# Cross-attention with a quantised feed-forward layer: one more sum with 256-column products, an earlier drain, and narrower dummy products at the head

**Trace summary.** How to read it: one execution, slowest core, us unless ns; L and a number is a source line. 1 busy time by engine, 2 the same in 40 slices (tenths; PEclk the granted TensorE clock), 3 DMA queues, 4 the chain that set the end, 5 groups by cost and what they waited for, 6 DMA issues and landing times.

```text
span 66.2 us, 1638 instructions; the slowest of 8 cores (64.4 to 66.2 us)
## 1 busy us (share of the span) xinstructions
PE 59.2 (89%) x445; PEld 45.4 (69%) x445; DVE 41.1 (62%) x113; ACT 35.2 (53%) x58; POOL 32.6 (49%) x44
## 2 busy tenths in 40 slices
PE   0999779999999999999999967999999899999640
PEld 0332468449896767887888836898988669959520
DVE  2033278198896969396898889834317118857740
ACT  0800026954999999898989997030313082326010
POOL 4844400991009989999989960004891003070000
PEclk9999985599999999999999999999999999999999
DMA  0596999999849997999999989999800000000000
GB/s 0 142 244 178 235 319 356 283 333 230 171 100 59 288 121 166 247 249 241 243 232 243 53 182 275 240 237 245 181 7 0 0 0 0 0 0 10 0 0 17
DMA packets 26792, 10.14 MB, mean 153 GB/s; under 512 B 25329, under 2 KB 25632, under 8 KB 26784
## 3 DMA queue, kind: packets, MB, share of 16 engines
q1 hardware_dynamic: 26640, 9.78, 72.1%
q10 hardware_dynamic: 144, 0.27, 1.2%
HBM read 3.72 MB, written 0.03 MB: 57 GB/s over the span
## 4 chain that ended last, share of the span: by engine, by line
PE 76%; DVE 7%; issue 5%; DMA 5%; ACT 2%; POOL 1%; DVEq 0%; ACTq 0%; POOLq 0%
PE scores L930 8%; PE attn L1060 6%; PE scores L931 6%; PE scores L932 6%; PE scores L944 5%; DMA xin<-in_x 5%; PE attn L969 4%; PE side L930 3%; PE side L932 3%; PE side L931 3%; PE side L1033 3%; PE scores L1052 3%; PE scores L1072 3%; PE attn L1088 3%; PE scores L1022 3%
## 5 line engine op out<-in xcount | busy, mean ns | idle before, releaser
L436 POOL TENSOR_TENSOR p_lo<-probs,p_hi 128x1501 f16<-128x1501 f32 x5 | 14.9, 2973 | 5.3 <-ACT p_hi L527 5.3
L519 ACT ACTIVATE probs<-scores,exp_bias 128x1501 f32<-128x1501 f32 x7 | 10.6, 1517 | 1.0 <-DVE exp_bias L684 0.9
L527 ACT CAST p_hi<-probs 128x1501 f16<-128x1501 f32 x7 | 10.1, 1446 | 0.5
L677 DVE TENSOR_REDUCE neg_max<-scores 128x1 f32<-128x1501 f32 x5 | 8.6, 1721 | 2.8 <-PE scores L932 2.8
L930 PE MATMUL scores<-ctxT_hi,qk_hi 128*128 128x512 f32 (+1 forms) x18 | 8.0, 447 | 0.0
L1060 PE MATMUL attn<-ones 128*128 128x128 f32 x56 | 7.0, 280 | 0.0
L931 PE MATMUL scores<-ctxT_lo,qk_hi 128*128 128x512 f32 (+1 forms) x18 | 7.0, 390 | 0.0
L1064 PE MATMUL scores<-dense 128*128 128x512 bf16 x14 | 5.6, 567 | 1.6 <-DVE dense L769 1.6
L932 PE MATMUL scores<-ctxT_hi,qk_lo 128*128 128x512 f32 (+1 forms) x18 | 6.9, 386 | 0.0
L1060 PEld LDWEIGHTS attn<-ones 128*128 128x128 f32 x56 | 6.5, 192 | 0.5 <-issue 0.5
L552 ACT COPY values<-scores 128x56 f32<-128x56 f32 (+1 forms) x6 | 1.3, 221 | 10.2 <-PE scores L1022 10.2
(11 more groups left out here) (170 smaller groups left out, 134.9 us busy)
## 6 DMA issues: line engine op xcount, KB each, us to landing
ffn<-in_ffn SPq DMA_DIRECT2D x1, 768.0 KB, 9.7
wk<-in_wk SPq DMA_DIRECT2D x2, 256.0 KB, 5.4
ctxT<-in_ctxT SPq DMA_DIRECT2D x2, 256.0 KB, 5.8
wv<-in_wv SPq DMA_DIRECT2D x1, 512.0 KB, 10.4
wo<-in_wo SPq DMA_DIRECT2D x1, 512.0 KB, 11.3
wq<-in_wq ACTq DMA_DIRECT2D x1, 260.0 KB, 3.9
wq<-in_wq SPq DMA_DIRECT2D x1, 256.0 KB, 7.1
ctxT<-in_ctxT SPq DMA_DIRECT2D x1, 239.0 KB, 6.9
```

The costliest lines, as they stand in the source:

```text
L436: pool.tensor_tensor(p_lo[:, t % PARTS, 0:COLS], probs[:, t % PROBS, :], p_hi[:, t % PARTS, 0:COLS], ALU.subtract).then_inc(p_lo_ready[t], 1)
L519: nc.scalar.activation(probs[:, t % PROBS, :], tile_scores(t), ACT.Exp, bias=exp_bias[:, t:t + 1], accum_out=row_sum[:, t:t + 1]).then_inc ...
L527: nc.scalar.copy(p_hi[:, t % PARTS, 0:COLS], probs[:, t % PROBS, :]).then_inc(p_hi_ready[t], 1)
L677: dve.tensor_reduce(neg_max[:, t:t + 1], tile_scores(t), AX.X, ALU.max, negate=True).then_inc(maximum_found, 1)
```

**Timings so far.**

| what | us |
|---|---|
| time, median of 3 runs | 68.31 (67.84 to 69.57) |
| the profiled execution's own time | 67.83 |
| its span, slowest core (core 7) | 66.2 |
| spans of cores 0 to 7 | 64.9, 65.9, 64.8, 65.1, 64.4, 65.9, 64.6, 66.2 |
| mean granted TensorE clock of cores 0 to 7 | 1.000, 0.995, 1.000, 0.988, 0.998, 1.000, 0.990, 0.974 |
| core 7, 10 to 13 us: granted TensorE clock | 0.51 |
| core 7, 40 to 55 us: TensorE busy | 14.61 |
| core 7, tile 3's sum: start of the first product, end of the last | 40.63, 42.61 |
| core 7, tile 5's sum: the same | 46.68, 48.69 |
| core 7, tile 5's sum: drained by one multiplication | 0.29, from 48.96 |

**Computes.**

```python
# per batch element: x is 56x128, the context 1500x128; 16 heads of 64
xn = stable_layernorm(_layernorm(x), g_in)
q = (xn @ Wq) * 64 ** -0.5                    # per head
k, v = split(ctx @ Wkv)                       # per head; null_kv is put in front: 1501 keys
attn = softmax(q @ k.T)                       # float32
x = x + stable_layernorm((attn @ v) @ Wo, g_out)
h = _layernorm(x)
# bitlinear: activations rounded to 8 bits by row, weights to -1, 0, 1
x = x + bitlinear(silu(bitlinear(h, w_gate)) * bitlinear(h, w_up), w_down)
```

**Modification.** Group 4 (tile 5) joins `TWO_SUMS`, and such a drain first waits for the drain before it, as they share a buffer. ScalarE copies the first group's spread before tile 5's exponentials instead of after tile 6's; VectorE drains the first group before tile 5's low part instead of before tile 6's. TensorE works out the first group's values before it turns the null rows. The dummy products at the head have 176 columns for 512, and there are 34 and 6 for 12 and 2.

```diff
-TWO_SUMS = (0, 2, 3)
+TWO_SUMS = (0, 2, 3, 4)
...
-WARM, WARM_X, WARM_NORM, WARM_Y, WARM_HIDDEN = 12, 2, 16, 1, 11
+WARM, WARM_X, WARM_NORM, WARM_Y, WARM_HIDDEN = 34, 6, 16, 1, 11
+NARROW = 176
...
             high_part(4)
+            copy_spread(0)
             exps(5)
             high_part(5)
             exps(6)
-            copy_spread(0)
             high_part(6)
...
                 if g in TWO_SUMS:
+                    if g:
+
+                        dve.wait_ge(attn_drained, g)
                     sums = both_sums(g)
...
             null_row(5)
+            drain_attn(0)
             low_part(5)
             invert_sums(6)
             null_row(6)
-            drain_attn(0)
             low_part(6)
...
             def keep_dense(n, bank):
                 for _ in range(n):
-                    nc.tensor.matmul(bank, dense[:, 0:P], dense[:], start=True, stop=True)
+                    nc.tensor.matmul(bank[:, 0:NARROW], dense[:, 0:P], dense[:, 0:NARROW], start=True, stop=True)
...
             context_sum(1, 0, CHUNKS)
+            values_of(0)
             turn_nulls()
-            values_of(0)
             context_sum(2, 0, CHUNKS)
```

**Outcome.** Run time went up by 3.6%.

The changed kernel takes 69.73 us (median of 6 runs, 69.35 to 71.34), the kernel before in runs beside them 68.08 us (66.87 to 70.0). The ratio is 1.0356, with an interval from 1.0222 to 1.049: slower, where 68.0 us was forecast with a range up to 68.8. Ratios, unlike the medians, leave out executions in which one die was slowed, and on the chips of two groups of experiments cores 0 to 3 were so (mean granted clock near 0.95) in nearly all runs of every kernel, so that there the spans of cores 4 to 7 are compared as well.

The account below looks back on a forecast made before the run. TensorE was taken to bound the kernel from the last score tile on. The earlier drain's 0.2 us and a head ending 0.13 us sooner were summed as 0.3 us, giving 68.0 us, range 67.1 to 68.8.

Parts of the forecast that it names:

- The earlier drain gains 0.2 us: Tail: with the first group drained before tile 5's low part, tile 3's sum begins at about 40.2 us instead of 40.40.
- The 256-column products save nothing, and the longer drain is off the path: Tile 5's sum: twelve chunks take 1.98 us in tile 3, 2.01 in tile 5; drain 0.9 for 0.3 us, delaying nothing.
- The head ends 0.13 us sooner: Head: dummies have 5,984 columns for 6,144, ending 0.13 us sooner; helps only cores where dummies, not the input, end last.
- The sum is 0.3 us to the good: Whole kernel: gains total 0.3 us, giving 68.0 us; the six later dummies cost nothing and weight loads stay hidden.
- The clock was named as the way to slower: Head: finer dummies might drop more cores to half clock, costing 1.3 us more, 69.6 us; chance of slower 0.05.

**Why the prediction was wrong.**

The main cause of the slowdown is where TensorE's code fetches fall. These are 16 KB packets on an instruction queue, moved by the same DMA engines as the data, and they moved when empty instructions alone were added to TensorE. On one chip the changed kernel took 1.0085 of the time before; with the head dummies put back to 12 and 2 of 512 columns 0.9948; and with those wide dummies plus 52 empty instructions between them 1.0112. So the narrow dummies' instruction count costs 1.4% there (1.0085 / 0.9948), and the rest of the change gains half a per cent (interval from a gain of 1% to none).

- **"The earlier drain gains 0.2 us": right.** The forecast set tile 3's sum at 40.2 us against 40.40, where TensorE turned the inverses just ahead of that sum (the sum itself began at 40.63). From VectorE's null row of tile 5 to tile 3's sum on TensorE it took 3.89 us for 4.15 before, a gain of 0.26 us. TensorE's wait for the drained sum (0.6 us) went, and the wait for the null rows grew from 0.3 to 0.5 us.
- **"The 256-column products save nothing, and the longer drain is off the path": open.** TensorE goes from turning tile 5's inverses to the next group's values in 2.24 us with two products a chunk and in 2.27 with three (two traces). But with wide dummies the whole change lowered the mean core span by 0.61 us (64.23 for 64.84), more than the drain's 0.26, and with narrow dummies, the earlier drain and tile 5 in three products nothing was lost (64.92 for 64.94 us on cores 4 to 7 of another chip). Whether the two sums give or cost by when the fetch comes was not separated.
- **"The head ends 0.13 us sooner": right.** On core 0 the product behind the dummies began at 6.69 for 6.81, and the weight loads stayed hidden.
- **"The sum is 0.3 us to the good": wrong.** The step that failed is the one that counted the dummies only in columns and put the further ones at nothing. With their weight loads they are 52 more instructions ahead of all others. A 16 KB fetch of TensorE's code, which in the kernel before passed just behind the last data (stream thinning out from 45.75 us, fetch at 46.1 us on core 4), now came while the last transposes were under way. There the stream stood for 2.6 us, and the low part of the last tile, the last thing that TensorE's sums need, landed 6.2 us after its issue instead of 3.5. Over eight cores the fetch began 2.8 us (median) behind that issue instead of 3.4; with wide dummies 4.3 us, and with wide dummies and the empty instructions 2.8 again. The landing was late (5.0 us or more) on 7 or 8, 0 and 6 cores of 8.
- **The earlier drain has a share.** It brings TensorE, and with it the fetch, forward against the transposes: the fetch began 2.9 to 3.0 us behind the last issue with the narrow dummies alone and 2.7 us with the earlier drain added. With the narrow dummies alone the last low part landed late on 4 of 16 cores in two traces; with the earlier drain added, on 6 of 8; in the two traces of the whole change, on 15 of 16. And a TensorE that arrives 0.26 us sooner waits so much longer.
- **The clock was named as the way to slower, but at the wrong place.** It was to drop at the head by narrow products. The drop from 9 to 13 us shows on one core of the trace before and on one after. What was new came behind the wait: the three waits of 1.8, 1.9 and 2.0 us in the two traces of the changed kernel were each followed by more than 3 us at 0.50 (1.2 GHz), while waits of 1.0 to 1.5 us in the same traces were not. The cost can be read from two cores: from the start of the last sum to the last projection core 4 took 54.87 - 49.42 = 5.45 us, and core 5, which had waited 1.4 us and kept its clock, 53.40 - 49.20 = 4.20. So on core 4 the wait took 1.9 us and the clock 1.25 us more behind it.

The Trainium skill (Runtime: NRT & Kernel Launch, Instruction fetch mechanics) says that code is refilled in 16 KiB blocks of 256 instructions by a DMA queue of the sequencer's own, and that the cost of crossing a block is mostly hidden. The trace agrees on the size: 4 packets with 0.07 MB in all. The cost differs: TensorE did not starve for code (on core 4 no wait over 0.2 us is without a named releaser), but the data around the fetch stood for up to 2.6 us.

What stays open is the size. The same kernel stood 3.6% above the kernel before in the first measurement and 0.9% in the one on another chip. A halved clock behind the wait, met more often, may be part of it. In all seven runs of the first the slowest core had a mean clock of 0.975 or less, in the second in 6 of 11; but a drop at the head gives such a mean too (0.974 on core 1 of the first trace, which waited only 0.2 us), so this doesn't show it. Why the chips differ was not found.

**What to carry to other kernels.**

Dummy or cheap instructions ahead of a tight DMA stream are not free even where their engine has time: their number shifts every later code fetch of that engine. Before changing an instruction count, look up the packets of the instruction queues and the last transfers that somebody waits for; here a fetch that came 0.6 us sooner against the last transpose's issue (2.8 us behind it for 3.4) made that transpose land late on 7 of 8 cores. A gain on an engine that feeds on a late stream moves its arrival, and part of the gain turns into a longer wait.

**What the runs showed of the hardware.**

- Beside a code fetch inside a stream of transposes the stream stood for up to 2.6 us over all 16 DMA engines of a core; on core 4 of the changed kernel the stop began 0.7 us ahead of the fetch's packet. The issue in SyncE's queue near the second fetch, else about 1.5 us, took 2.4 to 3.9 us on every core of the ten traces. Packets in flight at a stop are recorded as busy all the while (share 6.24 in half a microsecond).
- Landing times of the last transpose came in two kinds, 3.4 to 3.9 us and 5.0 to 6.2 us, with a single value between (4.3). Under 2.74 us from its issue to the fetch it was always the second kind (14 cores), over 3.19 us never (25 cores).
- 52 empty instructions at TensorE's head raised the mean span by 0.58 us alone (65.74 for 65.16, cores 4 to 7) and by 1.43 us with the rest of the change (65.66 for 64.23, all cores); in the first case the head ended 0.16 us later on core 0, which is part of it.
- TensorE waits of 1.8 to 2.0 us late in the kernel were followed by more than 3 us at half the clock, waits of 1.0 to 1.5 us in the same traces by none.
